# Four weight-block sums per query pair on GpSimd instead of VectorE, in an attention layer on eight cores

**Profiler page.** How to read it: one execution, slowest core, us unless ns; L and a number is a source line. 1 busy time by engine, 2 the same in 40 slices (tenths; PEclk the granted TensorE clock), 3 DMA queues, 4 the chain that set the end, 5 groups by cost and what they waited for, 6 DMA issues and landing times.

```text
span 3130.5 us, 39115 instructions; the slowest of 8 cores (3061.3 to 3130.5 us)
## 1 busy us (share of the span) xinstructions
PE 3061.4 (98%) x14017; PEld 1371.4 (44%) x14017; DVE 2502.9 (80%) x2496; ACT 2138.7 (68%) x2210; POOL 205.9 (7%) x278
## 2 busy tenths in 40 slices
PE   4999999999999999999999999999999999999999
PEld 3444444344444444444444444444444443344444
DVE  7655654778799898998989899898989989865555
ACT  6000001788899999999999999999999999800000
POOL 0000001000100000010000001001000000011110
PEclk8889999889999999999999999999999999999999
DMA  9678998543764564476366547536544734478775
GB/s 277 138 178 199 213 219 202 138 139 115 181 173 138 166 178 152 144 192 180 128 176 174 159 144 192 170 133 181 161 147 150 187 130 120 162 172 179 167 172 129
DMA packets 242600, 520.58 MB, mean 166 GB/s; under 512 B 144352, under 2 KB 160736, under 8 KB 225256
## 3 DMA queue, kind: packets, MB, share of 16 engines
q0 software_dynamic: 39456, 137.38, 26.4%
q10 hardware_dynamic: 15024, 216.54, 18.0%
q1 hardware_dynamic: 187928, 164.16, 17.8%
HBM read 577.24 MB, written 62.39 MB: 204 GB/s over the span
## 4 chain that ended last, share of the span: by engine, by line
PE 92%; DMA 3%; DVE 2%; SPq 2%; ACT 1%; issue 1%; DVEq 0%; ACTq 0%
PE p_sc L522 14%; PE p_sc L525 14%; PE p_ctx L537 14%; PE p_ctx L539 14%; PE p_q L397 11%; PE p_sc L452 6%; PE p_sc L546 6%; PE p_ctx L452 3%; PE p_q L452 3%; PE p_q L546 3%; PE p_ctx L546 3%; DMA xr<-x 2%; SPq L1451 1%; PE p_q L427 1%; DMA xring<-xops 0%
## 5 line engine op out<-in xcount | busy, mean ns | idle before, releaser
L703 ACT ACTIVATE ex<-p_sc 128x1024 bf16<-128x1024 f32 x2048 | 2033.6, 1028 | 118.9 <-PE p_sc L525 67.4
L522 PE MATMUL p_sc<-qt,KT 128*128 128x512 bf16 x2048 | 785.8, 384 | 14.4 <-ACT ex L703 6.9
L525 PE MATMUL p_sc<-qt,KT 128*128 128x512 bf16 x2048 | 784.7, 383 | 0.0
L537 PE MATMUL p_ctx<-ex,V 128*128 128x512 bf16 x2048 | 784.2, 383 | 0.3 <-ACT ex L703 0.3
L539 PE MATMUL p_ctx<-ex,V 128*128 128x512 bf16 x2048 | 784.2, 383 | 0.0
L1130 DVE TENSOR_TENSOR pair<-ex 128x2048 bf16<-128x2048 bf16 x512 | 623.8, 1218 | 164.5 <-ACT ex L703 163.6
L397 PE MATMUL p_q<-xring,ws 128*128 128x512 bf16 x1680 | 620.3, 384 | 3.2 <-DMA xring<-xops 1.6
L1009 DVE TENSOR_TENSOR acc<-acc,pair 128x2048 f32<-128x2048 f32 x224 | 512.0, 2286 | 3.3
L522 PEld LDWEIGHTS p_sc<-qt,KT 128*128 128x128 bf16 x2048 | 201.7, 99 | 299.7 <-ACT ex L703 64.5
L537 PEld LDWEIGHTS p_ctx<-ex,V 128*128 128x128 bf16 x2048 | 201.9, 99 | 247.2 <-issue 10.8
L539 PEld LDWEIGHTS p_ctx<-ex,V 128*128 128x128 bf16 x2048 | 201.9, 99 | 246.5 <-issue 20.5
(11 more groups left out here) (166 smaller groups left out, 2217.8 us busy)
## 6 DMA issues: line engine op xcount, KB each, us to landing
xring<-xops ACTq DMA_DIRECT2D x103, 2048.0 KB, 9.2
fslot<-wf POOLq DMA_DIRECT2D x64, 512.0 KB, 9.3
oslot<-wo POOLq DMA_DIRECT2D x64, 512.0 KB, 12.4
ws<-wq POOLq DMA_DIRECT2D x60, 512.0 KB, 8.0
xr<-x SPq DMA_DIRECT2D x16, 1024.0 KB, 13.6
cb<-xt SPq DMA_DIRECT2D x32, 512.0 KB, 8.1
part<-cb SPq DMA_DIRECT2D x32, 512.0 KB, 8.4
ob<-part SPq DMA_DIRECT2D x64, 256.0 KB, 8.1
```

What stands on the lines that cost most here:

```text
L522: m0 = t.matmul(p_sc[i % 2][:, 0:512], kt, q[:, 0:512], start=True, stop=True)
L525: t.matmul(p_sc[i % 2][:, 512:1024], kt, q[:, 512:1024], start=True, stop=True).then_inc(s_sc, 1)
L537: t.matmul(p_ctx[:, 0:512], v, ex[:, e:e + 512], start=(tc == 0), stop=(tc == 63))._wait_ge(s_ex, TILE[j, tc] + 1)
L703: s.activation(ex[:, e:e + R], p_sc[i % 2][:, :], AF.Exp, scale=ISQ)._wait_ge(s_sc, i + 1).then_inc(s_ex, 1)
```

**Starting point.**

- timed runs: 3132.65, 3472.59 and 3625.39 us
- profiled execution: 3132.04 us, span of the slowest core 3130.5 us
- spans of the eight cores: 3061.3 to 3130.5 us
- TensorE busy: 3061.4 us, 98%
- VectorE busy: 2502.9 us, 80%
- ScalarE busy: 2138.7 us, 68%
- GpSimd busy: 205.9 us, 7%
- share of TensorE in the chain that ended last: 92%

**Computes.**

```python
xn = _layernorm(x, axis=-1)                      # x: (2, 4096, 4096)
q  = rope((xn @ Wq) split into 32 heads of 128)
K, V = kv_cache[block_table]                     # 8 kv heads, 8192 keys
ctx = softmax(q @ K.T / sqrt(128)) @ V           # 4 query heads share a kv head
attn = ctx @ Wo
ffn  = xn @ W.T + b + (low-rank product, its rank picked per token by a softmax gate)
x = x + attn + ffn
```

**Change tried.** The four adds move, with their waits and semaphores, from VectorE's program into GpSimd's. On VectorE sums 1, 2, 3 stood behind three of the `pair` steps (steps 2 to 4 of 16 of the even head, 4 to 6 in the first), and sum 4 behind step 10. On GpSimd sums 1, 2, 3 stand in a row at the head of the even head's part, behind the wait for product k = 0 and the load of a part of `V`; sum 4 stands behind the load of the next pair's first block. Shapes and types stay.

```diff
@@ vector program
-                    if g in (2, 3, 4) and j > 0:
-                        weight_sum(m, g - 1)
-                    if g in (4, 5, 6) and j == 0:
-                        weight_sum(m, g - 3)
-                    if g == 10:
-                        weight_sum(m, 4)
@@ gpsimd program: weight_sum is the same function with g. for v.
+        def weight_sum(m, n):
+            w = lambda role: ws[W_SLOT[m, role]]
+            have = lambda role: g.wait_ge(s_w[W_SLOT[m, role]], 16 * W_LOADS[m, role])
...
+            elif n == 3:
+                g.wait_ge(s_ws, 4 * (m - 1) + 2)
+                g.wait_ge(s_qp, 7 * (m - 1) + 1)
+                g.tensor_sub(w(A11)[:, :], w(SUM1)[:, :], w(A11)[:, :]).then_inc(s_ws, 1)
...
             if j % 4 == 0 and j > 0:
                 g.wait_ge(s_cx, 64 * j)
                 gather_v(h, 3)
+            if j % 2 == 0 and j < 2 * NP_S:
+                for n in (1, 2, 3):
+                    weight_sum(m, n)
             if j % 2 == 0 and more:
                 if m == 1:
                     g.wait_ge(s_fp, F_DONE[NP, 1])
                 weights(m + 1, A11)
+            if j % 2 == 0 and j < 2 * NP_S:
+                weight_sum(m, 4)
+            if j % 2 == 0 and more:
                 g.wait_ge(s_qp, 7 * (m - 1) + 3)
                 g.wait_ge(s_ws, 4 * (m - 1) + 4)
                 weights(m + 1, A12)
```

More of the change, by code:

```diff
@@ L888, in rotate_first @@
             rotate(r, cb[q][:, :], q // 2, q % 2)
[L890 to L913, removed]
         def add_product(m, n):
@@ L1271, in gpsimd_program @@
                 f_load(p, i, a, k, f_slot(p, i))
+        def weight_sum(m, n):
+            w = lambda role: ws[W_SLOT[m, role]]
+            have = lambda role: g.wait_ge(s_w[W_SLOT[m, role]], 16 * W_LOADS[m, role])
+            if n == 1:
+                have(A21)
+                have(A22)
+                if m > 1:
+                    g.wait_ge(s_qp, 7 * (m - 2) + 6)
+                else:
+                    g.wait_ge(s_fp, F_DONE[NP, 6])
+                g.tensor_add(w(SUM1)[:, :], w(A21)[:, :], w(A22)[:, :]).then_inc(s_ws, 1)
+            elif n == 2:
+                have(A11)
+                g.wait_ge(s_ws, 4 * (m - 1) + 1)
+                g.tensor_sub(w(A21)[:, :], w(A21)[:, :], w(A11)[:, :]).then_inc(s_ws, 1)
+            elif n == 3:
+                g.wait_ge(s_ws, 4 * (m - 1) + 2)
+                g.wait_ge(s_qp, 7 * (m - 1) + 1)
+                g.tensor_sub(w(A11)[:, :], w(SUM1)[:, :], w(A11)[:, :]).then_inc(s_ws, 1)
+            else:
+                have(A12)
+                g.wait_ge(s_ws, 4 * (m - 1) + 3)
+                g.wait_ge(s_qp, 7 * (m - 1) + 2)
+                g.tensor_sub(w(A12)[:, :], w(A12)[:, :], w(A11)[:, :]).then_inc(s_ws, 1)
         g.wait_ge(s_bt, 16)
```

**Forecast.** The prediction took TensorE to bound the attention stage, busy all 135 us of a head pair. Stalls of 45 to 90 us in all, entered as 68, gave 3132 + 68 = 3200 us, range 3125 to 3280.

**Effect.** Run time went up by 2.8%.

The changed kernel is slower: 3231.06 us median (3223.29 to 3487.92, 4 runs), and its ratio to the kernel before is 1.0276 with a 95% interval of 1.0189 to 1.0364. Measured again on another chip the ratio was 1.0398, interval 1.0302 to 1.0494. Left are 3223.29, 3225.77 and 3236.34 us against 3132.65 and 3150.71 us. The profiled execution took 3225.77 us.

A forecast was written before the change was run, and what follows sets the result against it.

The forecast's parts named there:

- TensorE bounds the stage, and freeing VectorE of 4.9 us a pair gives next to nothing: Attention stage: TensorE busy all 135 us of a pair; dropping four VectorE sums, 73 us over 15 pairs, gains almost nothing.
- GpSimd takes about 4.5 us an add: GpSimd's sums: assumed about twice VectorE's 2.29 us for a 2048-column add without the fast 16-bit rate.
- Sum 3 comes early enough for product k = 2, but not by much: Head of a pair: sums 1 to 3 take 13.5 us or more; sum 3 is needed some 22 tiles after k = 0.
- A VectorE add with two operands in SBUF stands still beside a GpSimd add that reads there: VectorE in the attention stage: contention blocks its two-input adds during GpSimd adds, put at 18 us a pair.
- VectorE's pair of heads becomes 137 us, above TensorE's 135: VectorE's busy time over one head pair: 123.8 - 4.9 + 18 = 137 us.
- The first 30 us take about 10 us more, and the ring absorbs 8 tiles less the pair add: Pair's head: VectorE, already 28.6 us busy, takes 10 us more; ring allows about 8 us lag, less its own add.
- ScalarE and TensorE stall 3 to 6 us a pair, 45 to 90 us in all: Attention stage: VectorE's lag beyond the ring's slack stalls ScalarE, then TensorE, some 3 to 6 us a pair.
- one term of 68: Whole kernel: the stall of ScalarE and then TensorE, 68 us, the only addition to the 3132 us before.

**Why the forecast came near, and which step failed.**

The forecast was 3200 us, 68 us or 2.2% above the 3132 us of the kernel before. The measured ratio of 1.0276 is 86 us, 3218 us on that base, within its range of 3125 to 3280 us, and its direction held. On another chip the ratio was 1.0398, 125 us.

The main cause of the loss: while a GpSimd add with its operands in SBUF runs, VectorE's adds on operands there, and its small copies, stand still. Each of the 60 adds cost VectorE 3.28 us where making the sum itself had cost 1.22: its busy time rose by 123.8 us although 73.1 us of work were taken away. At the head of a pair VectorE has almost no idle time (28.6 of 30 us busy before the change), so it fell behind, the ring of exp tiles (in which ScalarE may be 12 tiles ahead of VectorE's adds, and no more) filled up, ScalarE stopped and then TensorE. With the four adds replaced by GpSimd fills of 3.6 us at the same places, which read nothing, the kernel took 1.0013 times the time before, so the adds are needed for the loss. That it is their reads, and not their kind or length, no run here separates. With no GpSimd arithmetic, but 2.27 us of needless work ahead of each sum on VectorE, it took 3191 and 3198 us against 3093. TensorE then waited 49.7 us for exp tiles, so lost time of VectorE is enough for such stalls; but it also waited 28.3 us for a late sum, a wait that the changed kernel doesn't have, so the nearly equal time is in part chance.

Point by point:

- "TensorE bounds the stage, and freeing VectorE of 4.9 us a pair gives next to nothing" held: TensorE was busy all 135 us of a pair before, and with fills in place of the sums VectorE was freed of them and the ratio was 1.0013.
- "GpSimd takes about 4.5 us an add" was near: 4.05 us when nothing holds it up, up to 5.94 when it stands behind a VectorE add. The Trainium skill (GPSIMD Engine Reference, 3.1) has 4497 ns for an fp32 add of 2048 elements; these are bf16 adds, and this trace's 4.05 us goes for them.
- "Sum 3 comes early enough for product k = 2, but not by much" held: TensorE waited for no sum made on GpSimd.
- "A VectorE add with two operands in SBUF stands still beside a GpSimd add that reads there" held: 5.90 us for an add of 2.29. The Trainium skill (SBUF — State Buffer, Who interferes with whom) says that such an add contends with GpSimd instructions that read SBUF and not with those that only write it, and that issue order decides which of the two blocks. The trace agrees: beside fills the pair adds kept 1217 ns in the mean, beside adds they had 1360, and a GpSimd add issued during a blocked VectorE add lasted 5.93 us.
- "VectorE's pair of heads becomes 137 us, above TensorE's 135" was wrong in its size. It took the full 4.5 us for each add, but a VectorE instruction waits only for what is left of the GpSimd add, 13.1 us a pair instead of 18, which makes 123.8 - 4.9 + 13.1 = 132 us. VectorE stayed under its limit over the pair, and still waited 101.5 us for ScalarE between 600 and 2500 us.
- "The first 30 us take about 10 us more, and the ring absorbs 8 tiles less the pair add" came out right in part by luck. The 10 us were 13.5 us of blocking less 3.7 us for the three sums taken away. In the pair looked at, 10.0 us were lost to blocking, and the 3.7 us gave nothing ahead of the stall, as the sums had stood behind the pair add that came late. ScalarE stood 5.81 us, so the ring took up only 4.2.
- "ScalarE and TensorE stall 3 to 6 us a pair, 45 to 90 us in all" was right: TensorE's waits for exp tiles rose by 66.6 us, 4.4 a pair. The step that failed is the sum, which ended there and put the time behind a stall at nothing. In the pair looked at TensorE ran at a granted clock of 0.50 as it started again, and over the whole kernel its busy time rose by 28.1 us for the same matmuls. The two terms make 94.7 us against the 93.7 by which the profiled span grew, where the forecast had one term of 68. A second term was left out as well: on single cores TensorE waited for a late rotation (the step that turns a product of the query projection into queries, and frees the bank it reads), 25.8 us on the slowest core on the other chip.
- The part of small instructions was overlooked. Half of the lost time in the pair looked at, 6.4 of 13.2 us, went to three 32x32 copies of 0.57 us together. With them made by a reduce, which isn't held up, 83.2 us of small instructions were saved, but VectorE's busy time fell by 14.6 us only, as the big adds waited instead. The kernel took 3182 and 3188 us, 33 us below the changed kernel, in two runs.
- That the three adds stand in a row isn't what costs. With two of them moved into the head before from the second pair on, 5.7 to 27 us from start to start, the ratio was 1.0393: TensorE's waits for exp tiles fell to 42.8 us, but 59.3 us of waits for a late rotation took their place. One add alone, the fourth, cost 1.0042.

The ratio of the same pair of kernels was 1.0276 on one chip and 1.0398 on another. The difference lies in the kernel before, which took 3141.7 us in the mean on the first and 3093.4 on the second; the changed kernel took 3228.5 and 3218.3. In the profiled execution of before on the first chip, core 2, the slowest, needed 3061.4 us of TensorE time for the matmuls that core 1 made in 3002.0; from 530 to 800 us its granted clock was 0.87 against 0.99. The slowest core of the changed kernel had 0.87 there too, and why it didn't lose as much by it stays open. So the smaller ratio comes from a longer time before, and not from a cheaper change.

**What to carry to other kernels.**

Before work moves from VectorE to GpSimd, count what it costs VectorE: here a 4.05 us add with its operands in SBUF took 3.28 us from a VectorE that was some 90% busy in its stage, against 1.22 us for making the sum itself, so the move added load to the engine it was to relieve. The runs point to judging such a load by the idle time ahead of the next deadline (a ring that fills, a bank that is to be free) rather than by the busy share of the stage: VectorE's pair still had 3 us to spare (132 of 135). Where TensorE is the bound, add to each stall the time at the lower clock behind it, here 28 us on 67.

**What the runs showed of the hardware that was not expected.**

- A GpSimd add of 128x2048 bf16 took 4.05 us undisturbed, 3.3 times VectorE's 1.22; a fill of the same block took 1.80 us.
- The wait goes by kind of instruction and not by size: 32x32 fp32 copies took up to 4.03 us beside GpSimd adds and up to 1.89 beside fills (0.17 usual), while tensor_reduce of the same 32x32 stayed at 0.18 or less, and one of 128x1024 kept its 1.21 us beside a running GpSimd add.
- Both sides wait for each other: the GpSimd adds reached 5.94 us.
- TensorE stood for 5.2 us; in the 5 us window in which it started again the granted clock was 0.50, in the next 0.83, and then 1.00 again.
